# One graph-attention layer over 8192 nodes: the products' moving columns laid out 264 wide instead of 258

**Profiler page.** One profiled execution on the slowest core, in us unless ns is written; L12 is line 12 of the kernel. 1 busy time (PEld: TensorE's weight loads), 2 busy tenths in 40 slices (PEclk: granted clock), 3 DMA queues, 4 the chain that ended last, 5 costly groups with the idle time before them and its releaser, 6 DMA issues.

```text
span 1032.6 us, 23832 instructions
## 1 busy us (share of the span) xinstructions
PE 975.0 (94%) x8487; PEld 834.5 (81%) x8611; DVE 904.5 (88%) x1319; ACT 764.1 (74%) x874; POOL 196.5 (19%) x315
## 2 busy tenths in 40 slices
PE   4877999999999999999999999999999998999997
PEld 2465788888888888888888888888888887887786
DVE  7899998899898988999889888988889878889885
ACT  5965886777778787887767788777777776767781
POOL 5377311111111111111111111111111111111100
PEclk8998999999999999999999999999999999999999
DMA  9996699999999999999999999999999999999960
GB/s 238 222 212 140 158 267 292 315 310 306 296 295 311 291 295 307 313 309 303 298 285 290 294 303 307 293 297 302 293 290 292 291 282 277 283 290 273 283 175 15
DMA packets 100029, 281.28 MB, mean 272 GB/s; under 512 B 9776, under 2 KB 34480, under 8 KB 100016
## 3 DMA queue, kind: packets, MB, share of 16 engines
q1 hardware_dynamic: 64304, 151.08, 53.9%
q0 software_dynamic: 35712, 130.04, 44.0%
HBM read 276.89 MB, written 4.19 MB: 272 GB/s over the span
## 4 chain that ended last, share of the span: by engine, by line
DMA 52%; DVE 19%; ACT 14%; issue 7%; PE 4%; SPq 2%; POOL 1%; ACTq 1%; DVEq 1%; POOLq 0%
DMA raw<-in_adj_dram 52%; ACT code L425 12%; DVE noedge L731 7%; DVE minus L752 2%; DVE code L742 2%; DVE both L770 2%; ACT scaled_plus L441 1%; SPq L260 1%; PE acc_plus L1044 1%; PE acc_minus L1045 1%; DVE minus L759 1%; DVE uv L613 1%; POOL uv L320 1%; DVE hn L872 1%; DMA uv<-in_x_dram 1%
## 5 line engine op out<-in xcount | busy, mean ns | idle before, releaser
L1044 PE MATMUL acc_plus<-uv,plus 128*128 128x258 f16 x4096 | 923.6, 273 | 28.4 <-DVE minus L759 24.0
L1045 PE MATMUL acc_minus<-uv,minus 128*128 128x258 f16 x4096 | 923.4, 275 | 0.0
L425 ACT ACTIVATE code<-s2row,s1bias 128x1024 int8<-128x1024 f32 x512 | 545.7, 1134 | 0.0
L1044 PEld LDWEIGHTS acc_plus<-uv,plus 128*128 128x128 fp8e4 x4096 | 402.9, 98 | 68.7 <-POOL uv L320 8.3
L1045 PEld LDWEIGHTS acc_minus<-uv,minus 128*128 128x128 fp8e4 x4096 | 399.8, 98 | 59.8
L417 ACT ACTIVATE noedge<-raw,small 128x1024 int8<-128x1024 int32 x128 | 146.8, 1147 | 205.2 <-DMA raw<-in_adj_dram 199.7
L260 POOL DMA_DIRECT2D raw<-in_adj_dram x248 | 137.5, 554 | 740.6 <-DVE noedge L731 713.0
L731 DVE TENSOR_SCALAR noedge<-raw 128x3072 uint8<-128x3072 int32 x128 | 225.5, 1761 | 11.4 <-issue 11.3
L742 DVE SCALAR_TENSOR_TENSOR code<-code,noedge 128x1024 uint32<-128x1024 uint32 x128 | 158.1, 1235 | 15.9
L752 DVE STREAM_TRANSPOSE minus<-code 128x1024 uint32<-128x1024 uint32 x128 | 159.3, 1245 | 4.4 <-PE acc_minus L1045 0.2
L757 DVE TENSOR_SCALAR plus<-minus 128x1024 uint32<-128x1024 uint32 x128 | 96.3, 752 | 4.4
(11 more groups left out here) (113 smaller groups left out, 294.9 us busy)
## 6 DMA issues: line engine op xcount, KB each, us to landing
raw<-in_adj_dram SPq DMA_DIRECT2D x264, 512.0 KB, 15.7
raw<-in_adj_dram POOLq DMA_DIRECT2D x248, 512.0 KB, 11.8
uv<-in_x_dram SPq DMA_DIRECT2D x16, 256.0 KB, 4.8
hn<-in_x_dram SPq DMA_DIRECT2D x32, 128.0 KB, 19.8
out_dram<-hn SPq DMA_DIRECT2D x32, 128.0 KB, 18.1
w_sb<-in_L_gnn_W_dram SPq DMA_DIRECT2D x1, 64.0 KB, 3.6
a_sb<-in_L_gnn_a_dram SPq DMA_DIRECT2D x2, 0.5 KB, 3.4
```

What stands on the lines that cost most here:

```text
L425: act.activation(code[:, slot, s * CC:(s + 1) * CC], s2row[:, h * CC:(h + 1) * CC], ACT.Sign, bias=s1bias_at(n, q, s)).then_inc(signs_read ...
L1044: pe.matmul(acc_plus[par][:, 0:2 * R], plus8[slot][:, gr % NT, k, :], uv[:, j, 0:2 * R], **ends)
L1045: ins = pe.matmul(acc_minus[par][:, 0:2 * R], minus8[slot][:, gr % NT, k, :], uv[:, j, 2 * R:4 * R], **ends)
```

**Starting point.**

| what | before |
|---|---|
| median of three executions | 1041.58 us (1036.35 to 1070.23) |
| the profiled execution's own time | 1034.28 us |
| its span | 1032.6 us |
| PE busy | 975.0 us (94%) |
| DVE busy | 904.5 us (88%) |
| ACT busy | 764.1 us (74%) |
| granted TensorE clock, mean | 0.987 |
| DMA | 281.28 MB, mean 272 GB/s |
| largest share of the chain that ended last | DMA raw<-in_adj_dram, 52% |

**Computes.**

```python
def _L0_gnn_ref(x, adj, W, a):
    h = x @ W                                   # [8192, 128]
    s1 = h @ a[:128, 0]
    s2 = h @ a[128:, 0]
    e = leaky_relu(s1[:, None] + s2[None, :], negative_slope=0.2)
    scores = where(adj > 0, e, -9e15)           # adj: [8192, 8192] int32
    attention = softmax(scores, axis=1)
    return elu(attention @ h)

h = maximum(layernorm(x), 0.0)
out = x + _L0_gnn_ref(h, adj, W, a)
```

**Change tried.** Each mask's 258 columns of a set get a stretch of 264 f16 elements (528 bytes) in place of 258 (516 bytes), so that in each set the columns of either mask begin on a multiple of 16 bytes; before, the starts went 0, 4, 8, 12 bytes past such a multiple, in turn. The products still move 258 columns; the six others are never read. `uv` grows by 1,536 bytes in each partition. To make room, `ones` moves into the part of `uv` that early scratch uses, and `sums` into `uv_more`, which is a buffer of the preparation only.

```diff
+    UW = 2 * R + 6
...
-        uv = sb("uv", [P, NJ, 4 * R], f16)
+        uv = sb("uv", [P, NJ, 2 * UW], f16)
...
-        sums = sb("sums", [P, 2, R], f32)
...
-        ones = sb("ones", [P, P], f32)
...
-        low_start = 3 * NJ // 4 * 4 * R
+        low_start = 3 * NJ // 4 * 2 * UW
...
-        w_t, w_sq, colmean_rep = [early[:, later + P * i:later + P * (i + 1)] for i in range(3)]
+        w_t, w_sq, colmean_rep, ones = [early[:, later + P * i:later + P * (i + 1)] for i in range(4)]
+        sums = uv_more[:, :, :, :].rearrange("p w k f -> p (w k f)")[:, 0:2 * R]\
+            .rearrange("p (i c) -> p i c", c=R)
...
-            lo = uv[:, NK * gr:NK * gr + NK, 2 * R * w + R:2 * R * w + R + F]
-            hi = uv[:, NK * gr:NK * gr + NK, 2 * R * w:2 * R * w + F]
+            lo = uv[:, NK * gr:NK * gr + NK, UW * w + R:UW * w + R + F]
+            hi = uv[:, NK * gr:NK * gr + NK, UW * w:UW * w + F]
...
                     ins = pe.matmul(acc_minus[par][:, 0:2 * R], minus8[slot][:, gr % NT, k, :],
-                                    uv[:, j, 2 * R:4 * R], **ends)
+                                    uv[:, j, UW:UW + 2 * R], **ends)
```

More of the change, by code:

```diff
@@ L513, in high_parts @@
                     act.wait_ge(uv32_ready, 2 * gr + w + 1)
-                    act.activation(uv[:, NK * gr:NK * gr + NK, 2 * R * w:2 * R * w + F],
+                    act.activation(uv[:, NK * gr:NK * gr + NK, UW * w:UW * w + F],
                                    uv32[gr % UVR][w], ACT.Copy).then_inc(high_ready, 1)
@@ L699, in denominators @@
                 for w in range(2):
-                    dve.tensor_scalar(uv[:, sets, 2 * R * w + F], bexp[:, w, sets], FP16_TOP, None,
+                    dve.tensor_scalar(uv[:, sets, UW * w + F], bexp[:, w, sets], FP16_TOP, None,
                                       ALU.mult).then_inc(den_ready, 1)
@@ L703, in denominators @@
                 for w in range(2):
-                    dve.scalar_tensor_tensor(uv[:, sets, 2 * R * w + R + F], bexp[:, w, sets], FP16_TOP,
-                                             uv[:, sets, 2 * R * w + F], ALU.mult, ALU.subtract)\
+                    dve.scalar_tensor_tensor(uv[:, sets, UW * w + R + F], bexp[:, w, sets], FP16_TOP,
+                                             uv[:, sets, UW * w + F], ALU.mult, ALU.subtract)\
                         .then_inc(den_ready, 1)
```

**Estimate beforehand.** Up to about 750 us TensorE's pace was taken to set the time or nearly so, with the loads of adj close behind. Half of a 20 us saving gave 1041.6 - 10 = 1031 us, range 1016 to 1045 us.

**Outcome.** The kernel now needs 1.8% more time.

| | before | changed |
|---|---|---|
| median of four executions, in alternation | 1055.9 us (1036.35 to 1098.98) | 1056.2 us (1048.03 to 1075.13) |
| ratio | | 1.0183, 95% interval 1.0112 to 1.0255 |
| the profiled execution's own time, its span | 1034.28, 1032.6 us | 1048.03, 1046.3 us |
| mean granted clock | 0.987 | 0.978 |

The ratio is that of the shorter executions of each kernel, the long ones of both left out; with all four of each, the medians are 0.3 us apart.

A forecast was written before the change was run, and what follows sets the result against it.

The forecast's parts named there:

- all of the gain lies in the start address: TensorE's products: aligned kind takes 109.3 ns to the next start, others about 112.7; moved tiles cost nothing the rows show.
- The size, 20 us at most: TensorE's pace: all 8192 products like the aligned kind save 2.5 ns each, 20 us; at 107.5 ns each, 36 us.
- I count on half of 20 us: Whole kernel: adj loads and growing waits let half of 20 us reach the end, none in stretches like the last.
- 1041.6 us: Whole kernel before the change: the time from which the forecast took 10 us to reach 1031 us.
- the loads take back everything: Loads of adj: they cancel the gain and the time stays at 1042 us; no separate chance, within 2% had 0.76.

**Why the prediction was wrong where it was, and right where it was.**

**The main cause.** How fast adj can be loaded sets the time, and the change touches only TensorE's pace. With one product in eight left out of the kernel before, the median was 1053.8 us against 1053.5 us with all of them: TensorE had some 115 us less to do, and no gain showed. The loads ran no faster for it either, at 282 to 299 GB/s from 150 to 900 us against 286 to 304. With a quarter of the loads of adj left out instead, the kernel before took 1013.3 us, with 2 us between its executions. The shorter products are real, but they end in longer waits for masks: 66 to 130 us over the span in three profiled executions of the changed kernel, 47 us in the one before.

**That all of the gain lies in the start address: right, as far as shown.** The forecast took 111.85 ns for a product before, and read from a few rounded starts that the kind that already began on 16 bytes took 109.3 ns. After the change the products took 110.0 ns at the full clock; sorted by kind, the products before took 109.6 ns where aligned and 111.9 to 113.5 ns where not. With no load of adj after the first pair of row blocks, the changed kernel took 13.9 us less than the kernel before with the same loads left out, and its pace went from 1343 to 1366 recorded products in 150 us. 8192 products at that difference of pace are 15 us, so nothing is left that the tiles moved to make room would have to explain; they weren't moved alone. The Trainium skill (TensorE: Matmul & The Clock Gate, section "Wait — 56ns, not 53.3ns?") puts a fixed 2.5 ns or so on top of the columns at the full clock; an estimate from it for 258 columns is 110.0 ns. The trace agrees to the digit where all columns are aligned, and shows 2 to 3.5 ns more for the other starts.

**The size, 20 us at most: a little large.** The forecast took 2.5 ns off each product, and the pace gained 1.85 ns: 8192 times that are 15 us. The two kernels without reloads of adj stand 13.9 us apart, the two with three quarters of them 14.2 us.

**The step that failed: "I count on half of 20 us", on top of 1041.6 us.** Both terms of that sum missed, together by 25 us. The gain of 10 us didn't come. The forecast took one profiled execution, in which TensorE ran nearly without a gap up to 750 us, as what the kernel does. That was an execution with fast loads: 1034 us, where 26 others of this kernel go from 1025 to 1119 us with a mean of 1065. With a quarter of the loads left out this kernel took 1012.0 to 1014.01 us in four executions, so what the others take above that is due to the loads. Over all executions the changed kernel has a mean of 1064.9 us and the kernel before 1065.4 us. The base of 1041.6 us was the median of three executions, and with a fourth it was 1055.9 us, 14 us higher. The prediction did name the outcome that the loads take back everything, as the strongest way to the other side, but it gave it too little weight; its mechanism was right, and its 1042 us rested on the same base. (The sum gives 1031.6 us; and products of 109.3 ns in place of 111.85 ask for loads 2.3% faster, 311 GB/s and not 309. Neither changes the reading.)

**The range of 1016 to 1045 us: too narrow.** It was built on three times, 1036 to 1070 us, and on a gain; the highest of the three was already outside it. The median came out at 1056.2 us, beside 1055.9 us for the kernel before in the same comparison. Even with no gain at all the forecast's own sum would have stayed inside the range; what took the median out of it is the base. That three executions put the base so low is chance, of the size that the spread of one kernel (1025 to 1119 us) allows.

**The first ratio, 1.8% slower.** Its interval, 1.011 to 1.026, excludes "no change", but it was taken from a few executions. Compared again on one chip, the changed kernel's median was 2.0% above the other's; on another chip it was 1.2% below. With all 16 and 26 executions the ratio of means is 0.9995 (0.986 to 1.013). A true cost or gain of about 1.3% under full loads can't be excluded by these runs, and the 14 us are just of that size; two ways to a cost can be judged. Reads of TensorE that hold up the loads: with three quarters of the loads, at 228 to 236 GB/s, the full 14.2 us were gained. The Trainium skill (SBUF — State Buffer, section "SBUF: two separate sides") says that transfers and the engines' accesses have separate ports and can't slow each other; these runs agree up to that rate. A lower clock after TensorE has run dry: with an eighth of the products left out the mean granted clock was 0.956, against 0.987 before, in the profiled executions, and the median stayed, as TensorE then has time to spare. For the changed kernel, whose clock was 0.978 to 0.984 in three profiled executions, this is an argument and wasn't tried by itself.

**Open:** what makes the loads' rate differ, between executions and within one (269 to 294 GB/s in the same execution). The trace shows the transfers taking longer and not why. What it does show is where: from the profiled execution before (span 1032.6 us) to the three of the changed kernel (spans 1034.5, 1046.3 and 1073.5 us), the median time from issue to landing of SyncE's loads of adj went from 15.7 to 16.6, 17.5 and 18.8 us, and that of GpSimd's stayed at 11.7 to 12.1 us. With a quarter of the loads left out, all of it GpSimd's, SyncE's landed in 7.9 us; the limit is one that the two queues share.

**What to carry to other kernels.**

Begin each product's moving columns on a multiple of 16 bytes where TensorE sets the pace: it gave 14 us of 1010 here for six unread columns behind each 258, and nothing that could be told from the spread where loads bind. Before such a change is priced, ask whether the engine is the limit in typical executions, and not only in the profiled one: the cheapest test is to leave out some of its work, and the second is to leave out part of the loads. Where executions of the same kernel spread by 9%, a 1 to 2% difference of a few executions is no finding; compare with the load relieved, where the spread here was 2 us.

**What the runs showed that was not expected.**

- With full refills the kernel before took from 1024.86 to 1119.44 us on one chip; with a quarter of the refills left out, from 1012.0 to 1014.01 us on the same chip. At TensorE's own pace the steady kernel moved 228 GB/s then, and it would have to move 300 to 304 GB/s with all of them.
- The DMA share of the profile hardly tells the two apart: 1.00 at 228 GB/s, where the loads keep up, 1.03 to 1.04 at 269 to 304 GB/s.
- What a misaligned start costs didn't grow with the distance from the multiple of 16 bytes: starts 4, 8 and 12 bytes past it all took 111.9 to 113.5 ns, an aligned one 109 to 110 ns.
